# First pass over 66 rows, products with V in two blocks a group, a buffer for each unit of exponentials

## The edit

Rows 64 and 65 of both stacks now hold zeros on the query side and ones on the key side, and the maxima's two rows move to 66 and 67 (MROW = 66). The first pass contracts over rows 0 to 65, the second over rows 0 to 67. The zeros come once by DMA from the right half of the mask tile, which is now left at zero; ones and zeros are waited for before the first pass of group 0 (for stacks 2 and 3, before the first pass of group 2) instead of before the first second pass. The ring of four exponential buffers becomes six buffers, one for each unit, the last two in the space of the qkv weights. The products with V are issued in two blocks: key tiles 2 and 3 of the last group at the end of step 1, key tiles 0 and 1 at the end of step 5.

```diff
--- before.py
+++ after.py
@@ -30,6 +30,7 @@
 HALF = 8
 TURNS = B * NH // HALF
 ROWS = 4 * HD
+MROW = ROWS + 2
 GH = 4
 GROUPS = B * NH // GH
 STACKS = 4
@@ -37,7 +38,6 @@
 VT = 32
 FIRSTS = 2 * GH + GH // 2 + 1
 UNITS = 6
-PRING = 4
 SRING = 2
 BRING = 3
 XRING = 4
@@ -137,7 +137,9 @@
 
         late = w2[:, E // 2:, :].rearrange("p e c -> p (e c)")
         xTs = late[:, 0:8192].rearrange("p (a c n) -> p a c n", a=2, c=KC)
-        pf = late[:, 0:8192].bitcast(F32).rearrange("p (r n) -> p r n", r=PRING)
+        pf = [late[:, 2048 * n:2048 * (n + 1)].bitcast(F32) for n in range(4)]
+        hw = wqkv[:, :, :, :].rearrange("p a c n -> p (a c n)")
+        pf += [hw[:, 0:2048].bitcast(F32), hw[:, 2048:3072].bitcast(F32)]
         wstg = late[:, 8192:8192 + 4096].bitcast(F32)
         wqkv_f = wstg[:, 0:1536].rearrange("p (c n) -> p c n", c=KC)
         wo_f = wstg[:, 1536:2048].rearrange("p (c n) -> p c n", c=KC)
@@ -160,7 +162,6 @@
         xg = hold_v[:, 0:1024].bitcast(BF16).rearrange("p (r n) -> p r n", r=XRING)
         xgT = hold_q[:, 512:1024].bitcast(BF16).rearrange("p (r n) -> p r n", r=2)
         ysb = hold_q[:, 1024:1536].rearrange("p (r n) -> p r n", r=2)
-        hw = wqkv[:, :, :, :].rearrange("p a c n -> p (a c n)")
         hf = hw[:, 0:2048].bitcast(F32).rearrange("p (r n) -> p r n", r=2)
         hhi = hw[:, 0:2048].rearrange("p (r n two) -> p r n two", r=2, two=2)[:, :, :, 1]
         hlo = hw[:, 2048:3072].rearrange("p (r n) -> p r n", r=2)
@@ -235,7 +236,7 @@
         w_hi, w_lo, x_hi, x_lo = sem("w_hi"), sem("w_lo"), sem("x_hi"), sem("x_lo")
         qkv_rdy, qkv_hi, qkv_lo, v_cp = sem("qkv_rdy"), sem("qkv_hi"), sem("qkv_lo"), sem("v_cp")
         ev_out = [sem(f"ev_out{m}") for m in range(4)]
-        ones_in = sem("ones_in")
+        ones_in = [sem("ones_in0"), sem("ones_in1")]
         stk_in = [sem(f"stk_in{k}") for k in range(STACKS)]
         mrow_in = [sem(f"mrow_in{k}") for k in range(STACKS)]
         bank_rdy, bank_free, m_hi = sem("bank_rdy"), sem("bank_free"), sem("m_hi")
@@ -340,12 +341,12 @@
 
                 sp.wait_ge(bank_free, TURN["m", g] + 1)
                 for part in range(2):
-                    sp.dma_start(qstk[ROWS + part:ROWS + part + 1, g % STACKS, :, :].rearrange("o h (i q) -> o (h i) q", i=QT),
+                    sp.dma_start(qstk[MROW + part:MROW + part + 1, g % STACKS, :, :].rearrange("o h (i q) -> o (h i) q", i=QT),
                                  mrow[:, g % 2, part, :]).then_inc(mrow_in[g % STACKS], 16)
 
             def load_ones(s):
-                sp.dma_start(kstk[ROWS:ROWS + 2, s:s + 2, :, :].rearrange("o s h (i q) -> o (s h i) q", i=QT),
-                             onesb[0:2, :].unsqueeze(1).to_broadcast([2, 2 * GH * QT, P])).then_inc(ones_in, 16)
+                sp.dma_start(kstk[ROWS:MROW + 2, s:s + 2, :, :].rearrange("o s h (i q) -> o (s h i) q", i=QT),
+                             onesb[0:4, :].unsqueeze(1).to_broadcast([4, 2 * GH * QT, P])).then_inc(ones_in[s // 2], 16)
 
 
             for m in range(4):
@@ -355,6 +356,8 @@
             load_stack(1)
             sp.wait_ge(cst, 17)
             load_ones(0)
+            sp.dma_start(qstk[ROWS:MROW, :, :, :].rearrange("o s h (i q) -> o (s h i) q", i=QT),
+                         maskb[0:2, P:2 * P].unsqueeze(1).to_broadcast([2, STACKS * GH * QT, P])).then_inc(ones_in[0], 16)
             store_qk(B - 1)
             for m in range(4):
                 sp.wait_ge(ev_out[m], B * 32)
@@ -437,7 +440,7 @@
             made(pool.memset(ones_f[:, :], 1.0))
             made(pool.memset(maskb[:, :], 0.0))
 
-            made(pool.affine_select(maskb[:, :], maskb[:, :], [[0, 2], [-1, P]], ALU.is_ge, NEG, base=0, channel_multiplier=1))
+            made(pool.affine_select(maskb[:, 0:P], maskb[:, 0:P], [[-1, P]], ALU.is_ge, NEG, base=0, channel_multiplier=1))
 
             made(pool.affine_select(before[:, :], onesb[:, :], [[1, P]], ALU.is_gt, 0.0, base=0, channel_multiplier=-1))
             made(pool.iota(e_i[:, :], [[1, E]], base=0, channel_multiplier=0))
@@ -453,7 +456,7 @@
 
                 _, heads, stride = SECOND[n]
                 pool.wait_ge(exp_done, UNITS * g + n + 1)
-                v = pf[:, (UNITS * g + n) % PRING, 0:stride * len(heads)].rearrange("p (h q) -> p h q", q=stride)[:, :, 0:P]
+                v = pf[n][:, 0:stride * len(heads)].rearrange("p (h q) -> p h q", q=stride)[:, :, 0:P]
                 pool.affine_select(v, v, [[0, len(heads)], [1, P]], ALU.is_ge, 0.0, base=0,
                                    channel_multiplier=-1).then_inc(sel_done, 1)
 
@@ -569,12 +572,11 @@
                 s = UNITS * g + n
                 kt, heads, stride = SECOND[n]
                 act.wait_ge(s2_rdy, s + 1)
-                if s >= PRING:
-                    g0, n0 = (s - PRING) // UNITS, (s - PRING) % UNITS
-                    act.wait_ge(pv_done, QT * g0 + SECOND[n0][0] + 1)
+                if g > 0:
+                    act.wait_ge(pv_done, QT * (g - 1) + kt + 1)
                 src = ps[:, S2B + 2 * (s % SRING):S2B + 2 * (s % SRING) + 2, :].rearrange("p b n -> p (b n)")
                 src = src[:, 0:stride * len(heads)].rearrange("p (h q) -> p h q", q=stride)[:, :, 0:S - P * kt]
-                dst = pf[:, s % PRING, 0:stride * len(heads)].rearrange("p (h q) -> p h q", q=stride)[:, :, 0:S - P * kt]
+                dst = pf[n][:, 0:stride * len(heads)].rearrange("p (h q) -> p h q", q=stride)[:, :, 0:S - P * kt]
                 act.activation(dst, src, ACT.Exp, scale=1.0 / HD ** 0.5).then_inc(exp_done, 1)
 
             def half_high(n):
@@ -976,7 +978,7 @@
                 i, heads = FIRST[n]
                 w = (i + 1) * P
                 for c, h in enumerate(heads):
-                    pe.matmul(bank[:, c * w:(c + 1) * w], qstk[0:ROWS, g % STACKS, h, i * P:w], kstk[0:ROWS, g % STACKS, h, 0:w],
+                    pe.matmul(bank[:, c * w:(c + 1) * w], qstk[0:MROW, g % STACKS, h, i * P:w], kstk[0:MROW, g % STACKS, h, 0:w],
                               start=(c == 0), stop=False, skip_group_check=True)
                 diagonal = bank[:, 0:w * len(heads)].rearrange("p (h n) -> p h n", n=w)[:, :, i * P:w]
                 pe.matmul(diagonal, identb[:, :], maskb[:, 0:P].unsqueeze(1).to_broadcast([P, len(heads), P]),
@@ -998,8 +1000,8 @@
                 banks = ps[:, S2B + 2 * (s % SRING):S2B + 2 * (s % SRING) + 2, :].rearrange("p b n -> p (b n)")
                 for c, h in enumerate(heads):
                     ins = pe.matmul(banks[:, c * stride:c * stride + S - kt * P],
-                                    kstk[0:ROWS + 2, g % STACKS, h, kt * P:(kt + 1) * P],
-                                    qstk[0:ROWS + 2, g % STACKS, h, kt * P:S], start=True, stop=True)
+                                    kstk[0:MROW + 2, g % STACKS, h, kt * P:(kt + 1) * P],
+                                    qstk[0:MROW + 2, g % STACKS, h, kt * P:S], start=True, stop=True)
                 ins.then_inc(s2_rdy, 1)
 
             def times_v(g, kt):
@@ -1012,7 +1014,7 @@
                     for c, h in enumerate(heads):
                         v = (g // (NH // GH) * QT + kt) * NH + g % (NH // GH) * GH + h
                         ins = pe.matmul(ps[VT * h:VT * (h + 1), PVB, kt * P:S], hold_v[:, v * VC:v * VC + VT],
-                                        pf[:, (UNITS * g + n) % PRING, c * stride:c * stride + S - kt * P],
+                                        pf[n][:, c * stride:c * stride + S - kt * P],
                                         start=(kt == 0), stop=(kt == QT - 1), skip_group_check=True)
                 ins.then_inc(pv_done, 1)
 
@@ -1023,6 +1025,7 @@
                     ins = pe.transpose(bank[:, i * P:(i + 1) * P], ot[:, i * P:(i + 1) * P], ident[:, :])
                 ins.then_inc(bank_rdy, 1)
 
+            pe.wait_ge(ones_in[0], 32)
             for n in range(FIRSTS):
                 first_pass(0, n)
             first_pass(1, 0)
@@ -1030,24 +1033,23 @@
             transpose_maxima(0)
             for n in range(2, 7):
                 first_pass(1, n)
-            pe.wait_ge(ones_in, 32)
             for g in range(GROUPS):
                 for step in range(UNITS):
                     second_pass(g, step)
                     for d, n in LOOK[step]:
                         if g + d < GROUPS:
+                            if g + d == 2 and n == 0:
+                                pe.wait_ge(ones_in[1], 16)
                             first_pass(g + d, n)
                     if step == MAXIMA_AT and g + 1 < GROUPS:
                         transpose_maxima(g + 1)
-                    if step == 0 and g > 0:
+                    if step == 1 and g > 0:
                         times_v(g - 1, 2)
-                    if step == 1 and g > 0:
                         times_v(g - 1, 3)
-                    if step == BACK_AT:
-                        if g > 0:
-                            outputs_back(g - 1)
+                    if step == BACK_AT and g > 0:
```

(3 more changed lines are left out.)

## What the kernel has to compute

```python
B, S, H = 4, 512, 256; num_heads = 16; head_dim = 16
qkv = einsum('bsh,oh->bso', x, w_qkv)            # q, k, v: [B, 16, S, 16]
scores = einsum('bhqd,bhkd->bhqk', q, k) / sqrt(16)
scores = where(tril, scores, finfo.min)
attn = einsum('bhqk,bhkd->bhqd', softmax(scores), v)
x = layernorm(x + attn @ w_o.T)
x = layernorm(x + moe(x))                         # top-2 of 16 experts, 256 -> 512 -> 256
```

## Where the time went without the edit

| | |
|---|---|
| median of 3 runs | 585.77 us (581.41 to 585.84) |
| profiled execution, its own time | 586.43 us |
| span of the profiled execution | 584.4 us |
| mean granted TensorE clock | 0.829 of full speed |
| granted clock, windows of 20 us from 87 to 267 us | 0.82 to 0.91 |
| TensorE busy | 457.5 us (78%) |
| VectorE, ScalarE, GpSimd busy | 279.7, 220.2, 253.1 us |
| first pass matmuls (line 979), their masks (line 982) | 71.0, 47.4 us |
| second pass (line 1000), products with V (line 1014) | 57.7, 62.2 us |

### Its profile

One profiled execution on the slowest core, in us unless ns is written; L12 is line 12 of the kernel. 1 busy time (PEld: TensorE's weight loads), 2 busy tenths in 40 slices (PEclk: granted clock), 3 DMA queues, 4 the chain that ended last, 5 costly groups with the idle time before them and its releaser, 6 DMA issues. The chain is left out here.

```text
span 584.4 us, 10810 instructions
## 1 busy us (share of the span) xinstructions
PE 457.5 (78%) x3583; PEld 270.5 (46%) x3587; DVE 279.7 (48%) x630; ACT 220.2 (38%) x368; POOL 253.1 (43%) x303
## 2 busy tenths in 40 slices
PE   3998999999999999997568340399989989999300
PEld 1652223333333333332457330278878878878200
DVE  2637445555555555551598866133323323333195
ACT  3540444445555555457233230022222222223235
POOL 2000234444444444445147776445555545553150
PEclk9995558888888888888985555599999999999755
DMA  8797024342324343222425420122222222221344
GB/s 294 246 297 218 1 73 110 74 109 73 108 73 127 86 123 89 85 73 74 144 74 109 107 74 0 47 65 82 74 64 80 72 72 72 73 72 56 135 179 144
DMA packets 47460, 60.33 MB, mean 103 GB/s; under 512 B 5876, under 2 KB 36996, under 8 KB 47428
## 3 DMA queue, kind: packets, MB, share of 16 engines
q1 hardware_dynamic: 41860, 47.52, 27.8%
q0 software_dynamic: 5568, 12.37, 7.0%
HBM read 40.80 MB, written 18.90 MB: 102 GB/s over the span
## 5 line engine op out<-in xcount | busy, mean ns | idle before, releaser
L705 DVE TENSOR_REDUCE m<-ps 128x1 f32<-128x512 f32 (+3 forms) x176 | 107.8, 638 | 86.2 <-PE ps L982 84.2
L578 ACT ACTIVATE w<-ps 128x1024 f32<-128x1024 f32 (+1 forms) x96 | 84.8, 885 | 109.7 <-PE ps L1000 109.7
L457 POOL TENSOR_SCALAR_AFFINE_SELECT w<-w 128x256 f32<-128x256 f32 (+1 forms) x96 | 46.3, 482 | 173.5 <-ACT w L578 172.5
L1134 PE MATMUL ps<-hold_q,w 128*128 128x128 bf16 x1128 | 91.6, 225 | 0.0
L1134 PEld LDWEIGHTS ps<-hold_q,w 128*128 x1128 | 76.5, 99 | 10.9 <-issue 0.7
L880 DVE TENSOR_TENSOR wqkv<-wqkv 128x512 bf16<-128x512 f32 x47 | 32.6, 694 | 93.2 <-ACT wqkv L628 93.2
L507 POOL DMA_INDIRECT hold_v<-x_scr,gidx x47 | 45.1, 960 | 61.9 <-PE ps L1122 57.0
L979 PE MATMUL ps<-w,hold_q 64*128 64x512 bf16 (+3 forms) x256 | 71.0, 330 | 1.2 <-ACT hold_v L549 1.0
L1147 PE MATMUL ps<-w,wqkv 128*128 x564 | 69.5, 272 | 0.1
L628 ACT ACTIVATE wqkv<-ps 128x512 f32<-128x512 f32 x47 | 28.1, 598 | 106.8 <-PE ps L1134 106.8
L1014 PE MATMUL ps<-w,hold_v 128*32 128x128 f32 (+3 forms) x512 | 62.2, 564 | 1.2 <-POOL w L457 1.2
(11 more groups left out here) (140 smaller groups left out, 462.1 us busy)
## 6 DMA issues: line engine op xcount, KB each, us to landing
hold_w<-W_dram SPq DMA_DIRECT2D x32, 512.0 KB, 5.0
q_scr<-w SPq DMA_DIRECT2D x16, 256.0 KB, 3.0
k_scr<-w SPq DMA_DIRECT2D x16, 256.0 KB, 3.2
hold_q<-q_scr SPq DMA_DIRECT2D x16, 256.0 KB, 3.8
w<-k_scr SPq DMA_DIRECT2D x16, 256.0 KB, 4.6
w<-y_scr SPq DMA_DIRECT2D x4, 1024.0 KB, 9.1
ax<-xT_dram SPq DMA_DIRECT2D x4, 512.0 KB, 7.7
x_scr<-hold_q SPq DMA_DIRECT2D x4, 512.0 KB, 5.0
```

Source lines behind the costliest of these rows:

```text
L457: pool.affine_select(v, v, [[0, len(heads)], [1, P]], ALU.is_ge, 0.0, base=0, channel_multiplier=-1).then_inc(sel_done, 1)
L578: act.activation(dst, src, ACT.Exp, scale=1.0 / HD ** 0.5).then_inc(exp_done, 1)
L705: dve.tensor_reduce(m8[:, g % 2, heads[0]:heads[-1] + 1, i], bank, X, ALU.max).then_inc(bank_free, 1)
L1134: ins = pe.matmul(ps[:, 2 + k, f * P:(f + 1) * P], w1[:, bass.ds(e, 1), o:o + P].rearrange("p o n -> p (o n)"), xgT[:, k, (r * KC + c) * P ...
```

## On the chip

Change in run time: -4.6%.

The kernel takes 558.41 us at the median (554.79 to 563.2, four executions) against 585.81 us (581.41 to 597.4, four executions): a ratio of 0.9536, 95% interval 0.9446 to 0.9625. Ratios here leave out executions in a slower state, in which the granted clock is lower, and so are not always the quotient of the medians. The profiled execution is the slowest of the four (563.2 us, granted clock 0.819, the other three 0.831 to 0.835), so its trace shows somewhat more time at the low clock than the median has.

A forecast was written before the change was run, and what follows sets the result against it. TensorE was taken to bound the attention loop: 585.8 us less 30 us over 16 groups plus 2 us for the start's wait gives 558 us, 8 in 10 between 548 and 573.

The forecast's parts named there:

- The sum of the steady group: In an attention-loop group, 1.5 us from first-pass pauses plus 0.45 us from products with V: about 1.95 of 13.66 us saved.
- the pauses of seven first-pass units: In each attention-loop group, TensorE's 0.11 us row-change pauses on entering and leaving seven first-pass units go, saving 1.5 us.
- the blocks: Products with V in two blocks instead of four save four row changes of 0.11 us, 0.45 us a group.
- Steps 2 and 3: Here ScalarE sets the pace before the outputs' transposes, so 0.9 us from four of 11 first-pass units becomes idle time.
- The start: At the stage's start, a wait for ones and zeros behind two stack loads adds about 2 us.
- a usual saving: About 1.95 us for an attention-loop group, with the first and last of 16 groups saving less.
- main term: In the attention loop, removed pauses and fewer blocks of products with V save 30 us over 16 groups.
- The rival: Attention-loop pauses occur at every operand change and stay; idle time of 1.6 us prolongs low clock: 590 us; slower 0.03.

## Afterwards

### Why the prediction was right, and what it had missed

**The main cause.** TensorE was the limit in the attention loop, and it paused at each change between a matmul over 64 rows and one over more. Before, a first-pass matmul started 0.17 us after a mask of 128 columns, and the mask 0.26 us after a first-pass matmul of 384 columns; after the change it is 0.05 and 0.17 us. To compare the kernels at the same clock, matmuls of no use were put into TensorE's idle stretch ahead of the outputs' transposes. A group then takes 12.18 us without the change and 10.43 us with it, 10.74 us with the 66 rows but four blocks of products with V, and 11.69 us with two blocks but 64 rows: of 1.75 us a group the rows alone bring 1.44. In time it is 574.1 us at the median without the change, 540.9 with it, 551.3 with the 66 rows alone and 561.3 with the two blocks alone. These medians flatter the change somewhat, because four of five executions without it had a lower granted clock (0.847 to 0.858, against 0.871); between the profiled executions it is 28.1 us and not 33.2.

The Trainium skill, TensorEngine Tiling (Array Packing), Key Properties, says that changing the tiling mode drains TensorE. The traces fit this, with about 0.11 us a change, if 64 rows and 66 rows are two modes, which no run here shows. Whether the time is a drain or a weight load that can't go ahead, no run separated either.

**The sum of the steady group was nearly right.** The prediction took 1.54 us for the pauses of seven first-pass units and 0.45 us for the blocks, 1.95 us as it rounded it. Measured at clock 1.00: 1.44 us for the rows alone, 0.49 for the blocks alone, 1.75 for both. Most of the missing 0.18 us is one wait. In the last step of a group (step 5) a first-pass matmul of the changed kernel starts 0.21 us after its mask (145.45 to 145.66), where with 66 rows and four blocks it is 0.06 us. The waits view of the changed kernel from 90 to 260 us puts it down to VectorE's normalisation of the outputs, which frees a PSUM bank (who waited for whom: total us, times, longest); the four times are the four groups that begin at full clock:

```profile
PEld ps L981 <- DVE ax L720: 1.1, 4, 0.3
```

**Steps 2 and 3 gave nothing, as forecast.** The prediction said that ScalarE's chain of exponential, cast, output copy, exponential and maxima fixes this stretch, so that the pauses of four units there turn into idle time. From the second-pass matmuls of step 2 to the outputs' transposes it is 3.64 us before (193.24 to 196.88) and 3.64 us after (173.20 to 176.84):

```profile
193.24 0.50 PE L1000 MATMUL ps<-hold_q,w 66*128 66x384 bf16 x2
...
173.20 0.50 PE L1002 MATMUL ps<-hold_q,w 68*128 68x384 bf16 x2
```

With the cast moved out of the chain the group became 0.53 us shorter (10.43 to 9.90 us).

**The start cost 1.4 us, not 2.** The first matmul of the first pass starts 3.3 us later (43.60 and 46.89 us). The timeline of the changed kernel puts the idle time ahead of it down to the DMA of the zeros, which is issued behind two stack loads:

```profile
43.60 0.37 PE L979 MATMUL ps<-w,hold_q 64*128 64x512 bf16 x1 [0.96 <-ACT hold_v L549]
...
46.89 0.38 PE L981 MATMUL ps<-w,hold_q 66*128 66x512 bf16 x1 [4.09 <-DMA hold_q<-maskb]
```

Of these 3.3 us only 1.4 arrive at the first second-pass matmul, which waits for the maxima's DMA (2.9 us in the kernel before).

**The step that was missing is the clock.** The prediction left the low clock out of the sum, as if its cost stayed the same, and named its growth only as the other side. The cost did grow: against the full-clock periods, the low clock took 13.66 - 12.18 = 1.48 us of a group before, and 12.47 - 10.43 = 2.04 us on average after, in the profiled execution, which is 4.8 us above the median (0.50 of full speed for 3.5 us a group before, for 6.8 us in seven of twelve groups after; 0.50 and 1.00 are 1.2 and 2.4 GHz). So the twelve groups gave 14.7 us there and not 23. In return the stretch from the first second-pass matmul to the first outputs' transposes, more than one group long, gave 7.4 us where the sum had counted at most a usual saving. Before, it lasted 28.08 us, all at a clock of 0.50; after, 20.71 us at 0.65 on average (window, length, TensorE's busy time and matmuls, clock, DMA share, GB/s):

```profile
60.43:81.14 20.71, 19.45 (x106) 0.65 0.19 53
```

Two errors of opposite sign, next to a right main term: 558.4 us against 558 is closer than the reasoning deserves, and luck had a part in it.

**The rival was half right.** It said that the pauses would stay and that idle time grown from 0.7 to 1.6 us keeps the clock low for longer. The clock was low for longer, though the idle time ahead of the transposes grew to 1.03 us only: the rest of the time that the pauses left went to two first-pass matmuls a group in this stretch, whose weight loads wait 0.5 us each at most for VectorE's reductions (11.3 us in 24 waits from 90 to 260 us). But the pauses went, so its 590 us didn't come about. How near it was is shown by the parts on their own, without the filler: with the 66 rows but four blocks the kernel took 590.4 us (565.5 to 595.7), with two blocks but 64 rows 596.6 us, though both have shorter full-clock periods than the kernel before (10.74 and 11.69 against 12.18 us). The clock turned whole groups of them to 17.3 and 17.7 us. The Trainium skill, TensorE: Matmul & The Clock Gate, Part 1, says that the low level is the default and that activity releases it. The traces agree in that filler matmuls in the idle stretch put every steady group of the changed kernel at 1.00. They do not bear out that being busy is enough: with only the buffers and the stacks' layout of the change, TensorE was busy for all of a group of 19.31 us, and the clock stayed at 0.50.

**What stays open.** Groups with the same 1.03 us of idle time ran at 1.00 in one part of the loop and fell in another. In the steady groups no fall was seen once the idle stretch was filled, but what picks the groups that fall without the filler, and what ends a long low stretch, is not known. Nor is it separated whether the filler works by ending the idle time or by adding dense matmuls. An execution's time for such a kernel is therefore uncertain by several us.

### What to carry to other kernels

Read start times, not durations, to find what one matmul costs the next, and don't let matmuls over 64 rows alternate with matmuls over more: 66 rows beside 128 showed no pause here, and the two rows of zeros cost nothing in the loop and 1.4 us once at its start. Then look at the granted clock beside every short idle stretch of TensorE in a loop: moving 0.6 us of ScalarE's work out of the chain that made TensorE wait brought the changed kernel from 558.4 to 529.2 us, more than the change itself, and matmuls of no use in the gap brought 17.5 us. Judge the parts of a change with the clock held, or a gain of 20 us can look like none.

### What was not expected of the hardware

- The granted clock fell in stretches of two lengths: some 3.5 us in each group of the kernel before, 6.8 us in the changed kernel, although the engine's longest idle time in a group was only 0.73 and 1.03 us.
- Once low, it can stay low over whole groups in which TensorE is busy almost all the time: 16.90 of 17.29 us busy at 0.50 with 66 rows but four blocks, and 19.31 of 19.31 us with only the buffers and the stacks' layout of the change. (Busy times include pauses between the matmuls of a row.)
- Adding five matmuls a group (1.24 us of busy time) to the bounding engine made the changed kernel 17.5 us faster.
- The time of one kernel spreads with its clock: 565.5 us at a mean granted clock of 0.825 and 595.7 us at 0.766 are two of ten executions with 66 rows but four blocks; four of the filled changed kernel lie between 537.0 and 542.1 us.
